# First attention of a two-layer kernel: keys in partitions, four head groups in 32-row tiles, batches of 512 tokens unrolled

### Which function is being tuned?

```
def _L0_xattn_ref(q_input, kv_input, key_padding_mask, W_Q, b_Q, W_K, b_K, W_V, b_V, W_O, b_O):
    q = q_input @ W_Q + b_Q
    k = kv_input @ W_K + b_K
    v = kv_input @ W_V + b_V
    # q, k, v are split into 16 heads of 8
    sim = jnp.einsum('bhqd,bhkd->bhqk', q, k) / jnp.sqrt(jnp.float32(D_H))
    mask = key_padding_mask[:, None, None, :]
    sim = jnp.where(mask, neg_inf, sim)
    attn = jax.nn.softmax(sim, axis=-1)
    out = jnp.einsum('bhqk,bhkd->bhqd', attn, v)
    out = out.transpose(0, 2, 1, 3).reshape(B, LQ, D_MODEL)
    return out @ W_O + b_O

x = x + _L0_xattn_ref(_layernorm(x, axis=-1), ctx_1024, mask_BxS2_bk0, ...)
x = x + _L0_ffn_ref(_layernorm(x, axis=-1), ...)   # routes each token to 2 of 8 experts
```

### What does the change do?

The scores are made with the keys in partitions: four groups of four heads lie at 32 rows each, and per batch of 512 tokens three blocks of 103 or 102 (head, key) rows are matmuls of 32 rows by 512 tokens, one per group. So the exponentials come out turned, and the values are 64-column matmuls of 512 tokens, with the sums from columns of ones in the same matmul. The maximum of each head and token is found by a second set of scores with the tokens in partitions (`tops`), split into three bfloat16 parts (`split`), turned (`turn_neg`) and added to the scores by a matmul. `divide`, `project` and `add` go by batches. The loop over the batches is unrolled, the maxima of the next batch and the routing of the batches behind stand between its steps, and the rows of the routing have two buffers. In the setup the placing of the values by matmuls is left out, the loads for the keys are on ScalarE's queue, GpSimd fills its constants in another order, and the layer norms of batches 1 to 3 stand in the loop's first pass. Hunks that only rename semaphores or allocate are cut.

```diff
-PARTS = ((0, 6), (6, 11), (11, 16))
...
+HG = H // 4
+GK = HG * KL
+KW = (103, 103, 102)
+KB = len(KW)
...
-        rows1, rows2 = sb("rows1", TG * RW), sb("rows2", TG * RW)
+        rows1, rows2 = ([sb(f"rows{c}_{n}", TG * RW) for n in range(2)] for c in (1, 2))
...
+            def make_keys():
+                pe.wait_ge(in_keys, 16 * 5)
+                pe.wait_ge(ctx_ready, 1)
+                mm(bank(1, 0, B * KL), wk[:], ctx_t[:]).then_inc(k_done, 1)
...
+            def tops(g, u):
+                t, pair = u // 2, u % 2
+                b0 = 2 if g == 0 and u % 2 else 4
+                W(pe, max_read, g * 2 * TG + u - (g == 0))
+                for i in (2 * pair, 2 * pair + 1):
+                    rows = slice(32 * i, 32 * i + 32)
+                    mm(bank(b0 + i % 2, 0, GK), queries[rows, (g * TG + t) * P:(g * TG + t + 1) * P], keys[rows, g * GK:(g + 1) * GK], stop=False)
+                for i in (2 * pair, 2 * pair + 1):
+                    rows = slice(32 * i, 32 * i + 32)
+                    last = mm(bank(b0 + i % 2, 0, GK), pick[rows, g * P:(g + 1) * P], hide[rows, :], start=False)
+                last.then_inc(max_ready, 1)
...
+            def turn_neg(g):
+                pe.wait_ge(split_ready, g + 1)
+                for t in range(TG):
+                    last = mm(bank(5, t * P, (t + 1) * P), neg_parts[:, t * P:(t + 1) * P], ident_b[:])
+                last.then_inc(neg_done, 1)
+            def scores(g, m):
+                n = g * KB + m
+                a, w = m * KW[0], KW[m]
+                for i in range(4):
+                    if i % 2 == 0:
+                        W(pe, exp_done, 2 * (n - 1) + i // 2 + 1)
+                    rows = slice(32 * i, 32 * i + 32)
+                    mm(bank(i)[0:w, :], keys[rows, g * GK + a:g * GK + a + w], queries[rows, g * S:(g + 1) * S], stop=False)
+                if m == 0:
+                    pe.wait_ge(neg_ready, g + 1)
+                for i in range(4):
+                    rows = slice(32 * i, 32 * i + 32)
+                    last = mm(bank(i)[0:w, :], sums_of[rows, a:a + w], neg_t[rows, :], start=False)
+                    if i % 2:
+                        last.then_inc(s_done, 1)
+            def values(g, m):
+                n = g * KB + m
+                for i in range(4):
+                    if i % 2 == 0:
+                        pe.wait_ge(exp_done, 2 * n + i // 2 + 1)
+                    c = 64 * (i % 2)
+                    last = mm(bank(6 + i // 2)[c:c + 64, :], vals[0:KW[m], ((m * B + g) * 4 + i) * 64:][:, 0:64],
+                              two(probs, n, 4 * S)[0:KW[m], i * S:(i + 1) * S], start=(m == 0), stop=(m == KB - 1))
                 last.then_inc(pv_done, 1)
+            def project(g):
+                pe.wait_ge(o_ready, g + 1)
+                for t in range(TG):
+                    for c in range(2):
+                        last = mm(bank(6, t * D, (t + 1) * D), heads_out[:, c * S + t * P:][:, 0:P], wo_halves[:, c * D:(c + 1) * D],
+                                  start=(c == 0), stop=(c == 1))
+                last.then_inc(proj_done, 1)
...
+            def attend(g):
+                ahead, behind = g + 1 < G, g > 0
+                scores(g, 0)
+                if behind:
+                    project(g - 1)
+                else:
+                    turn_xn(1, 4)
+                    make_queries(1, 5)
+                    scores(0, 1)
+                    pe.wait_ge(q_ready, 2)
+                if ahead:
+                    tops(g + 1, 0)
+                if behind:
+                    scores(g, 1)
+                else:
+                    pe.wait_ge(vals_ready, KB)
+                    turn_emb(7)
+                    turn_xn(2, 6)
+                    pe.wait_ge(emb_read, 1)
+                    make_queries(2, 7)
+                if g > 1:
                     if ahead:
-                        scores(t + 1, j + 1, g + (j + 1) // TG, 0)
-                    if not first and j == 1:
-                        pe.wait_ge(qt_ready, t + 2)
-                        route_turn(0, g - 1, 6)
-                    if behind:
-                        turn_heads(t - 1)
+                        pe.wait_ge(max_read, (g + 1) * 2 * TG + 1)
+                    route_rank(0, g - 2, 4)
+                    pe.wait_ge(r[0]["pos_read"], g - 1)
+                if ahead:
+                    tops(g + 1, 1)
+                if not behind:
+                    turn_xn(3, 6)
+                    pe.wait_ge(q_ready, 3)
+                    make_queries(3, 7)
+                    pe.wait_ge(q_ready, 4)
+                    pe.wait_ge(ones_ready, 1)
+                else:
+                    pe.wait_ge(added, g)
+                values(g, 0)
+                if ahead:
+                    tops(g + 1, 2)
+                scores(g, 2)
+                if ahead:
+                    tops(g + 1, 3)
+                if behind:
                     if ahead:
-                        scores(t + 1, j + 1, g + (j + 1) // TG, 1)
-                    if behind:
-                        project(t - 1)
+                        pe.wait_ge(max_read, (g + 1) * 2 * TG + 4)
+                    route_turn(0, g - 1, 4)
+                values(g, 1)
+                if behind:
+                    pe.wait_ge(r[0]["xgt_ready"], g)
+                if ahead:
+                    tops(g + 1, 4)
+                values(g, 2)
+                if behind:
                     if ahead:
-                        scores(t + 1, j + 1, g + (j + 1) // TG, 2)
-                    if not first and j == 1:
-                        route_logits(0, g - 1, 6)
-                    elif not (final and j >= TG - 2):
-                        if not first and j == 0:
-                            pe.wait_ge(r[0]["pos_read"], g)
-                        queries(t + 2, j)
-                    if not first and j == 3:
-                        pe.wait_ge(*((r[0]["logits_read"], g) if final else (qt_ready, t + 3)))
-                        route_rank(0, g - 1, 6)
-                    values(t, g)
-                    if not first and j == 1:
-                        pe.wait_ge(r[0]["logits_read"], g)
-                        queries(t + 2, j)
-            pe.wait_ge(consts_ready, 1)
+                        pe.wait_ge(max_read, (g + 1) * 2 * TG + 5)
+                    route_logits(0, g - 1, 4)
+                    pe.wait_ge(r[0]["logits_read"], g)
+                if ahead:
+                    for u in range(5, 2 * TG):
+                        tops(g + 1, u)
+                    turn_neg(g + 1)
+                else:
+                    route_rank(0, g - 1, 4)
+            turn_ctx()
+            make_keys()
+            turn_xn(0, 2)
+            make_vals()
+            make_queries(0, 3)
             pe.wait_ge(keys_ready, 1)
-            pe.wait_ge(dve_setup, 4 + NBLK)
-            queries(0, 0)
-            for part in range(len(PARTS)):
-                scores(0, 0, 0, part)
-            queries(1, 1)
-            attend(0, True, False)
-            with pe.Fori(1, G - 1) as g:
-                attend(g, False, False)
-            attend(G - 1, False, True)
-            turn_heads(NT - 1)
-            project(NT - 1)
+            pe.wait_ge(selects_ready, 1)
+            pe.wait_ge(q_ready, 1)
+            for u in range(2 * TG):
+                tops(0, u)
+            misc()
+            turn_neg(0)
+            pe.wait_ge(vals_ready, 1)
+            pe.wait_ge(misc_read, 1)
+            pe.wait_ge(max_read, 2 * TG)
+            for g in range(G):
+                attend(g)
+            project(G - 1)
...
+            def exps(g, m):
+                n, w = g * KB + m, KW[m]
+                if n == 0:
+                    act.wait_ge(misc_read, 1)
+                W(act, pv_done, n - 1)
+                for half in range(2):
+                    act.wait_ge(s_done, 2 * n + half + 1)
+                    sc_.activation(two(probs, n, 4 * S)[0:w, half * 2 * S:(half + 1) * 2 * S], ps[0:w, half * 2 * S:(half + 1) * 2 * S],
+                                   ACT.Exp, bias=mask_bias[0:w, m * B + g:m * B + g + 1]).then_inc(exp_done, 1)
+            def sums(g):
+                act.wait_ge(pv_done, (g + 1) * KB)
+                W(act, o_ready, g)
+                copy(den[0:32, :], ps[32:64, 6 * 512:8 * 512])
+                copy(den[64:96, :], ps[96:128, 6 * 512:8 * 512], den_ready)
...
+            def spread_keys():
+                dve.wait_ge(k_done, 1)
+                chain(v.tensor_scalar(k_t[:], bank(1, 0, B * KL), bk[:], None, ALU.add))
+                v.tensor_tensor(keys.rearrange("p (b h k) -> p b h k", b=B, k=KL), spread(k_t[:].rearrange("p (b k) -> p b k", b=B), 4),
+                                spread(spread(head4[:], B, 1), KL, 3), ALU.mult).then_inc(keys_ready, 1)
...
+            def tops(g, u):
+                b0 = 2 if g == 0 and u % 2 else 4
+                dve.wait_ge(max_ready, g * 2 * TG + u + 1)
```

(261 more changed lines are left out.)

407 lines of the change are left out of this document (148 added, 259 removed).

### What does the profiler show before the change?

How to read it: one execution, slowest core, us unless ns; L and a number is a source line. 1 busy time by engine, 2 the same in 40 slices (tenths; PEclk the granted TensorE clock), 3 DMA queues, 4 the chain that set the end, 5 groups by cost and what they waited for, 6 DMA issues and landing times.

```text
span 586.7 us, 12350 instructions
## 1 busy us (share of the span) xinstructions
PE 391.9 (67%) x2611; PEld 329.9 (56%) x2613; DVE 328.0 (56%) x1329; ACT 236.8 (40%) x725; POOL 199.5 (34%) x284
## 2 busy tenths in 40 slices
PE   0569999989795876999994137542048787887710
PEld 0326778767573675888883126531047676777600
DVE  4975576656654283111111966766517777777755
ACT  1105555445351213665563012321127767676600
POOL 8370000501305051554543600555502434434423
PEclk9879998879785596999998555555559999999955
DMA  6670000100001024566663200101243534444243
GB/s 143 201 202 16 1 1 1 35 5 9 28 1 37 1 76 153 155 174 182 181 174 99 85 1 0 37 32 38 80 124 94 137 115 129 117 127 135 65 131 106
DMA packets 48919, 50.30 MB, mean 86 GB/s; under 512 B 7515, under 2 KB 34199, under 8 KB 48887
## 3 DMA queue, kind: packets, MB, share of 16 engines
q1 hardware_dynamic: 43191, 39.80, 24.9%
q0 software_dynamic: 4544, 9.61, 4.6%
q10 hardware_dynamic: 1152, 0.54, 0.3%
HBM read 37.72 MB, written 12.20 MB: 85 GB/s over the span
## 4 chain that ended last, share of the span: by engine, by line
DVE 27%; PE 26%; issue 16%; SPq 10%; DMA 7%; POOL 6%; ACT 3%; DVEq 3%; ACTq 0%; POOLq 0%
PE ps L563 21%; POOL xslots L493 6%; PE ps L566 5%; SPq L381 3%; DVE v_heads L1486 3%; SPq L382 3%; SPq L375 2%; DVE x L1574 2%; DVE yst L1499 2%; DMA xslots<-rows,row_both 2%; DMA yslots<-v_heads,ret 1%; DVE v_heads L1500 1%; DVE stats L1130 1%; ACT k_heads L1075 1%; DVE v_heads L1186 1%
## 5 line engine op out<-in xcount | busy, mean ns | idle before, releaser
L519 POOL DMA_INDIRECT yslots<-v_heads,ret x78 | 78.9, 1012 | 124.1 <-DVE v_heads L1501 39.6
L1008 ACT ACTIVATE v_heads<-ps,vec_t 128x128 f32<-128x128 f32 x312 | 89.2, 369 | 58.2 <-PE ps L563 54.8
L563 PE MATMUL ps<-w,v_heads 128*128 (+1 forms) x702 | 94.8, 274 | 8.0 <-DVE v_heads L1487 5.8
L563 PE MATMUL ps<-xs_t,w 128*128 128x128 f32 x624 | 89.8, 289 | 10.6 <-DMA w<-in_L_ffn_W 7.5
L563 PEld LDWEIGHTS ps<-w,v_heads 128*128 128x128 f32 x702 | 86.9, 192 | 12.8 <-DVE v_heads L1487 9.8
L563 PEld LDWEIGHTS ps<-xs_t,w 128*128 128x128 f32 x624 | 79.0, 198 | 15.0 <-issue 8.0
L493 POOL DMA_INDIRECT xslots<-rows,row_both x32 | 31.0, 968 | 145.4 <-DVE row_both L1366 136.9
L1470 DVE TENSOR_TENSOR v_heads<-ps,b_all 128x128 f32<-128x128 f32 x39 | 11.4, 292 | 79.4 <-PE ps L563 79.4
L566 PE MATMUL ps<-ident,xs 128*128 128x128 f32 x78 | 24.9, 320 | 41.8 <-DMA xs<-xslots 31.6
L493 POOL DMA_INDIRECT xslots<-v_heads,row_both x32 | 31.0, 970 | 57.3 <-DVE row_both L1366 39.9
L563 PE MATMUL ps<-k_heads,q_t 128*128 (+2 forms) x96 | 48.1, 587 | 0.5 <-ACT q_t L895 0.5
(11 more groups left out here) (280 smaller groups left out, 731.3 us busy)
## 6 DMA issues: line engine op xcount, KB each, us to landing
w<-in_L_ffn_W SPq DMA_DIRECT2D x78, 256.0 KB, 2.7
xs<-xslots SPq DMA_DIRECT2D x78, 66.0 KB, 1.9
k_heads<-yslots SPq DMA_DIRECT2D x8, 264.0 KB, 4.8
xn_both<-yslots SPq DMA_DIRECT2D x8, 256.0 KB, 4.4
yslots<-v_heads,ret POOLq DMA_INDIRECT x78, 2.5
x<-in_x SPq DMA_DIRECT2D x4, 256.0 KB, 3.7
out<-x SPq DMA_DIRECT2D x4, 256.0 KB, 2.6
xslots<-pads SPq DMA_DIRECT2D x8, 66.0 KB, 2.2
```

The source lines that it names most:

```text
L519: gp.indirect_dma_start(out=yslots[:, :], out_offset=bass.IndirectOffsetOnAxis(ap=ret[:, n:n + 1], axis=0), in_=ys[:, n * RW:(n + 1) * RW] ...
L563: return te.matmul(o, a, b, start=start, stop=stop, **kw)
L1008: last = sc_.activation(two(hid, j, F)[:, c * P:(c + 1) * P], bank(j % 2, c * P, (c + 1) * P), ACT.Gelu if k == 0 else ACT.Relu, bias=b1_t ...
```

### How long did it take before?

| | before |
|---|---|
| median of 3 runs | 587.0 us (585.07 to 589.13) |
| profiled execution, its own time | 588.86 us |
| its span | 586.7 us |
| PE busy | 391.9 us, 67% of the span |
| DVE busy | 328.0 us, 56% |
| ACT busy | 236.8 us, 40% |
| POOL busy | 199.5 us, 34% |

### Did it help?

New time over old: 1.024, so slower.

The changed kernel took 600.0 us (598.3 to 604.0) where the kernel before took 586.0 (584.3 to 589.1): 1.024 times as long, 95% interval 1.019 to 1.028. It is slower by 14 us; 556 us was forecast. Where some executions of a kernel took over 1.5% longer than its fastest, its ratio is of the others.

What follows compares the result with a forecast made beforehand. The prediction took TensorE to bound the kernel around the change; from 587 us it subtracted 21 for an earlier last add and 10 for the second row buffer, giving 556 us, range 538 to 582, with 0.84 for faster by over 1%.

Steps and rivals of the forecast that it cites:

- 30 to 32 us per batch: First attention's new loop: each 512-token batch's length with waits, putting the last add near 155 instead of 176.6, 21 us gained.
- reductions, split, division and routing (about 27 us): VectorE's work in the loop, which would bind if the 32-row tiles overlapped fully, with TensorE at about 17 us.
- Thirty-one us for the first batch: First batch of the attention loop: covered by the same 30 to 32 us per batch as the others.
- Half an overlap of the 32-row tiles: TensorE matmuls in the loop: between about 37 us per batch one after the other and about 17 fully overlapped.
- The way that was named for a slower kernel: Loop: no tile overlap and summed maxima waits, 45 us per batch, last add at 210, about 610 us; slower chance 0.08.
- Ten us from the second row buffer: Tail after the loop: a second buffer for routing rows gives back about 10 of 13 us of waiting for the scatter.
- The setup: Before the loop: placing matmuls go, only the first batch is normalised, first scores at about 28 us instead of 40.14.

### Why was the prediction wrong?

The forecast was 556 us and faster; the kernel took 600 us, slower than the 586 before.

**The main cause is the division of the heads, which the forecast counted as work of VectorE and not as a wait of TensorE.** The forecast took 30 to 32 us per batch "with waits": TensorE's matmuls, half overlapped, beside VectorE's "reductions, split, division and routing (about 27 us)". As a sum of work that was near: in the four batches VectorE was busy for 21.0 to 29.8 us and TensorE for 21.3 to 31.5. But the batches took 37.3 to 49.8 us, because the engines waited for each other, and the longest wait was for the division, to which the forecast gave neither a price nor a wait of its own. TensorE's waits in the changed kernel's loop (31.04 to 198.20 us), the four largest (us in total, times, longest):

```profile
PE ps L566 <- DVE k_heads L1315: 23.2, 4, 9.1
PE ps L569 <- DVE xn_both L1232: 11.7, 3, 5.0
PE ps L566 <- DVE neg_max L1295: 8.4, 8, 1.8
PE ps L566 <- DVE neg_parts L1308: 6.4, 4, 1.9
```

The first line is the division (reciprocal, then multiplication), the second the layer norms, the third the maxima and the fourth their split. Before, the reciprocal covered 16 elements per partition and took 255 ns. By batches it covers 1024 elements, because the tokens lie along the free dimension, two halves of 512, while the partitions only repeat each sum for its head's eight dims; it took 6.55 us: 6.4 ns an element, against 1.22 us for the multiplication of the same shape behind it and 0.69 us for a multiplication by a constant in its place. Four of them are 26 us, in a program order in which TensorE's project waits for them (4.7 us in each of the first three batches, 9.1 us in the last), and all of the next batch but its first block of scores stands behind project. With the reciprocal alone replaced by a multiplication by one, so that the heads are not divided, the kernel took 582 us, 0.990 of the kernel before (0.984 to 0.995), against 1.024 with it: some 20 us, of which 17 show in the loop of the profiled executions, and more than the whole loss of 14. The Trainium skill, page "VectorE: DVE Perf Modes", section "First, the fixed hardware budget", says that the reciprocal divides iteratively with a repeat count of eight. The trace agrees in kind: 6.55 us is 9.5 times 0.69 and 5.4 times 1.22.

The price stood in the trace of the kernel before, in its small reciprocals:

```profile
L1491 DVE RECIPROCAL hrs<-hrs 128x1 f32<-128x1 f32 x39 | 6.0, 155 | 0.4 <-ACT hrs L1019 0.4
L1564 DVE RECIPROCAL spans<-spans 128x8 f32<-128x8 f32 x4 | 0.8, 200 | 5.9 <-ACT spans L1102 5.9
L1211 DVE RECIPROCAL inv<-ps 128x16 f32<-128x16 f32 x16 | 4.1, 255 | 11.8 <-PE ps L563 11.8
```

From 1 to 8 elements the time rises by 45 ns, 6.4 ns an element; for 1024 elements that is an estimate of 6.7 us.

**Thirty-one us for the first batch: wrong.** The forecast gave all four batches the same length. The first took 49.8: the layer norms of batches 2 and 3 stood on VectorE behind maxima of the next batch, which waited for the turning, the copy and the query matmul of the norm before, and the values of batch 0 stood behind all of it until 62.9 us. With those two norms ahead of the maxima the values began at 55.3, and the kernel took 596.9 us, 0.9% less. With this order and without the reciprocals the batches took 41, 37, 32 and 30 us: the forecast length was reached in the two last.

**Half an overlap of the 32-row tiles: wrong, on the good side.** The forecast let the two passes of a float32 matmul on one tile spoil half of the overlap. Eight passes of 512 columns, four tiles with two each, took 2.05 us at a granted clock of 0.50 and 1.12 us at 1.00:

```profile
172.05 1.12 PE L566 MATMUL ps<-xn_both,k_heads 32*102 32x512 f32 x8
...
172.99 0.39 PE L566 MATMUL ps<-neg_t,sums_of 32*102 32x512 bf16 x4
```

At the 1.69 ns a column of the kernel before, the four would take 3.46 us in a row, so 1.12 us is 3.1 times as fast (3.7 times by the 0.94 us from this group's start to the next). The Trainium skill, page "TensorE: Matmul & The Clock Gate", section "Measured speedup vs the span model", has 3.07 for four such tiles. The trace agrees: it is at that or above. The way that was named for a slower kernel was tiles that do not overlap and waits of the maxima that add up, 45 us per batch. The batches took 41.6 us on average, so the time ended on that side, but by another way: the tiles overlapped, and the waits for the maxima (8.4 us behind the reductions and 6.4 behind the split) are smaller than those for the division.

**The clock.** With these waits TensorE's granted clock was 0.64 to 0.77 in the batches, against 0.91 to 0.92 in the first three quarters of the loop before, and at the lower of its levels (1.2 GHz, in place of 2.4) project took 3.78 us and eight passes of the values 3.68 instead of 1.94. This ate part of the repair: in the run without reciprocals one batch, at 0.64, gained 0.7 us, and others, at 0.82 and 0.78, 4.9 and 11.9. Matmuls of zeros in the waits raised the clock to 0.80 to 0.87, but the time by 0.8% only, which is not resolved. The low clock goes with the waits; its own share in the time is open.

**Ten us from the second row buffer: mis-sized.** The forecast expected about 10 of 13 us of waiting back, by taking the add at 176.34 for the last; the last ended at 182.0, and VectorE's wait for the scatter was 3.62 us. From last add to first load the tail went from 37.1 to 35.8 us. Part of the 3.6 us was given back: one scatter issue took 3.30 us where the others took 0.96, beside a fill of 3200 columns that the change made longer (528 before):

```profile
225.44 2.73 DVE L1580 MEMSET v_heads<- 128x3200 f32 x1 [0.62 <-issue]
225.96 3.30 POOL L496 DMA_INDIRECT xslots<-rows,row_both  x1 [0.30 <-issue]
```

All six traces of kernels with the long fill show such an issue of 3.30 or 3.31 us beside it; that the fill causes it was not tried.

**The setup: right in kind.** The loop's first scores were forecast at about 28 us and came at 31.6: 8.5 of the 12 us were gained.

What stays open: the changed kernel without reciprocals, with the norms first, still took 576 us and not 556. Its loop took 141 us where the forecast had 127. Its first two batches are 41 and 37 us, at a granted clock of 0.71 and 0.64, and no run settled how much of that is the clock. TensorE's waits for the maxima and their split did not shrink in it (9.6 and 6.4 us); in batches 1 to 3 the scores for all maxima go through one pair of TensorE's result banks in turn, and no run gave them a second pair. Nor did a run keep the division and make it cheaper: the runs without it leave it out.

### What carries over to other kernels?

When work is regrouped, price each operation by its elements, not by its old duration: two or three small shapes in the trace of before give a fixed part and a rate (155 ns for 1 element, 200 for 8, 255 for 16), and the rate decides in the larger shape (6.55 us for 1024). A sum of work per engine is not enough: when one engine is made fast, forecast the loop by the chain of handovers that is left, in program order, and count how often the next batch stands behind a slow step of the last. And find the landmark of a term in the rows (the last add, not one like it) before sizing a wait from it.

### What did the runs show of the hardware?

Column halves overlap too: eight passes of 512 columns in 64-column tiles took 1.94 us, where the price of the kernel before gives 3.46 us in a row.

A short VectorE instruction can stand long beside GpSimd's fills. In the setup two instructions of 128x4, 0.16 us elsewhere, took over 3 us; the second stands behind the first and ended with it:

```profile
6.68 3.41 DVE L1204 TENSOR_SCALAR nw_y<-rstd 128x4 f32<-128x4 f32 x1
6.69 1.97 POOL L466 MEMSET rows<- 128x528 f32 x4
6.79 3.30 DVE L1206 TENSOR_TENSOR nw_t<-nw_t,nw_v 128x4 f32<-128x4 f32 x1
```

In the profiled execution without reciprocals, whose setup is the same, the first began 0.15 us before the fills. Both took 0.16 us, and the loop began 3.3 us earlier:

```profile
6.56 0.16 DVE L1204 TENSOR_SCALAR nw_y<-rstd 128x4 f32<-128x4 f32 x1
6.68 0.16 DVE L1206 TENSOR_TENSOR nw_t<-nw_t,nw_v 128x4 f32<-128x4 f32 x1
...
6.71 2.04 POOL L466 MEMSET rows<- 128x528 f32 x4
```

The Trainium skill, page "SBUF — State Buffer", section "Who interferes with whom", describes VectorE and GpSimd as contending for a shared pair of ports; these rows fit that, and no run here separates it from other causes. Whether the scatter of 3.30 us beside VectorE's fill is a case of it, no run shows either.
